# Projections of cross attention 1 moved ahead, a new start order in cross attention 0, and two element-wise passes of cross attention 3 on other engines

### Which function is being tuned?

```python
def _L1_xattn_ref(H, T, mask, Wq, Wk, Wv, Wo):      # layer 0: the same shape, with biases
    q = shape(H @ Wq, Lq) * dph ** (-0.5)           # 16 heads of 16
    k = shape(T @ Wk, Lkv)
    v = shape(T @ Wv, Lkv)
    scores = jnp.einsum('bhqd,bhkd->bhqk', q, k) + ext
    attn = jax.nn.softmax(scores.astype(jnp.float32), axis=-1)
    ...
def _L0_ffn_ref(...):                               # w1, a convolution over the rows, silu, quantised w2
    ...
def _focus(x, focusing_factor):                     # cross attention 3: on q and on k
    x = jnp.abs(jnp.where(x >= 0, x, 0.01 * x)) + 1e-6
    nrm = x.mean(axis=-1, keepdims=True)
    return jax.nn.softmax(jnp.log(x) * focusing_factor, axis=-1) * nrm
...
x = x + _L0_xattn_ref(_layernorm(x), ctx_1024, ...)
x = x + _L0_attn_ref(...)
x = x + _L0_ffn_ref(...)
x = x + _L1_xattn_ref(_layernorm(x), ctx_1024, ...)
...
x = x + _L3_xattn_ref(_layernorm(x), ctx_1024, ctx_1024, ...)
```

### What does the change do?

Cross attentions 0 and 1 get an order each. The first four K tiles and six of the eight first V chunks of cross attention 1 are issued within layer 0's feed forward, with their loads, the splits and two stacks. In cross attention 0 the loads of x and of small constants move to ScalarE's DMA queue, others later; the splits of the first keys are shared by VectorE and Pool; V chunks stand between row maxima; the queries go through DRAM in two halves. In cross attention 3 the leaky maximum is one Prelu pass with its row sum on ScalarE, with one table set named for the stage, and the scaling of the logarithms is on Pool. Cut to its core:

```diff
+def xattn_first(L):
+    if L:
+        yield ("QT",)
+        yield ("QF",)
+        yield ("ANYB",)
+        yield "QW", 0
+        yield "QW", 1
+        yield "V", 0, 3, None
+        yield "QR", 0
+        yield "V", 0, 7, None
+        yield "K", 1, 0
+        yield "QR", 1
+        yield "ST", 2
+        yield "ST", 3
+        between = {1: (("K", 1, 1),), 4: (("K", 1, 2), ("L", 0)), 7: (("K", 1, 3), ("L", 1)), 10: (("M", 0),)}
+        for n, r in enumerate([*rowmax(0), *rowmax(1)][:12]):
+            yield r
+            yield from between.get(n, ())
+        return
+    yield "K", 0, 0
+    yield ("QT",)
+    yield "K", 0, 1
+    yield "SPL", 0
+    yield ("QF",)
...
+    between = {1: (("V", 0, 5, None),), 3: (("K", 1, 1),), 4: (("V", 0, 2, None),), 6: (("K", 1, 2), ("ST", 2)),
+               7: (("V", 0, 6, None), ("L", 0)), 9: (("K", 1, 3), ("ST", 3)), 10: (("M", 0), ("V", 0, 3, None)),
+               11: (("V", 0, 7, None), ("L", 1))}
...
+        EARLY = [[("V", 0, 0, None), ("V", 0, 4, None), ("K", 0, 0)], [("K", 0, p) for p in range(1, 4)],
+                 [("V", 0, 1, None)], [("V", 0, 5, None)], [("V", 0, 2, None)], [("V", 0, 6, None)]]
         def l0f_pe():
+            xattn_pe(1, EARLY[0])
             turn_pe("h0f", XQ, (dv, "xq0"), dv, ac)
...
                 feat_pe(("f0", m), w1, m * 128, HT, 2, (ac, "hb", m))
-            ring = Ring(pair)
+            xattn_pe(1, EARLY[1])
+            ring = Ring(pair[0:2])
             for t in range(NT):
+                if t >= 2:
+                    xattn_pe(1, EARLY[t])
...
+            xattn_pe(1, EARLY[4])
             for m in range(8):
...
+            xattn_pe(1, EARLY[5])
             end(pe, "l0f")
         def l0f_act():
             after(ac, "l0a")
+            xattn_act(1, EARLY[0])
             turn_act("h0f", 1)
...
+            xattn_act(1, EARLY[1])
             ac.wait_ge(po, "whole")
             for t in range(NT):
                 ac.wait_ge(dv, "hqb", t)
                 ac.e.activation(HQ[:, t, :], hq1[:, t % 2, :], ACT.Identity, bias=whole, scale=1.0).then_inc(*ac.at("hq", t))
+                if t < 2:
+                    xattn_act(1, EARLY[t + 2])
...
+            vconst(1, 0)
+            vconst(1, 2)
+            for p in range(4):
+                split_pool(1, 0, p)
             end(po, "l0f")
...
         def l0x_act():
+            ac.e.dma_start(X[:, :, :], tiles(D["x"])).then_inc(*d_x.at())
+            ac.e.dma_start(idf[:, :], D["c_id"]).then_inc(*d_id.at())
...
         def l0x_sp
-            sp.e.dma_start(WK[:, 0:1536], D["c_msk"]).then_inc(*d_const.at())
...
         def l3x_dve
-                        dv.e.scalar_tensor_tensor(out=ax[:, j, :], in0=ax[:, j, :], scalar=1.0,
-                                                  in1=tile["p3", u, j // 2][:, (j % 2) * 256:(j % 2) * 256 + 256],
-                                                  op0=ALU.mult, op1=ALU.max, accum_out=sv[:, j:j + 1]).then_inc(*dv.at())
...
-                    dv.e.tensor_scalar(axf, axf, ff, -1.0, ALU.mult, ALU.mult).then_inc(*dv.at("n3", u))
...
         def l3x_act
-                    for j in range(2):
-                        ac.e.activation(AX3[u % 3][:, 2 * j:2 * j + 2, :].rearrange("p a b -> p (a b)"), tile["p3", u, j],
-                                        ACT.Copy, scale=-0.01).then_inc(*ac.at("c3", u, j))
+                    for j in range(NB):
+                        ac.e.activation(AX3[u % 3][:, j, :], tile["p3", u, j // 2][:, (j % 2) * 256:(j % 2) * 256 + 256],
+                                        ACT.Prelu, alpha=-0.01, accum_out=ST3[u % 5][:, j:j + 1]).then_inc(*ac.at())
...
-            ln_act("ln3x", ACT.Ln)
+            ln_act("ln3x")
+            ac.e.preload_act_table_set("natural_log_exp_and_others")
...
         def l3x_pool
+                    po.e.tensor_scalar(axf, axf, ff, -1.0, ALU.mult, ALU.mult).then_inc(*po.at("n3", u))
```

More of the change, by code:

```diff
@@ L105, in across, with rowmax, xattn_order @@
     return src.rearrange("(a n) -> a n", a=1).to_broadcast([128, n])
[L108 to L129, removed]
-        yield r
[L131 to L137, removed]
+def rowmax(s):
+    for n in range(8):
+        yield "R", s, n
+def xattn_first(L):
[22 more added lines that the diff above has]
+    yield ("QF",)
+    yield "SPL", 1
+    yield "K", 0, 2
+    yield "K", 0, 3
+    yield "QW", 0
+    yield "QW", 1
+    yield "SPL", 2
+    yield "SPL", 3
+    yield "QR", 0
+    yield "V", 0, 0, None
+    yield "ST", 0
+    yield "V", 0, 4, None
+    yield ("ANYT",)
+    yield "V", 0, 1, None
+    yield ("ANYB",)
+    yield "K", 1, 0
+    yield "QR", 1
+    yield "ST", 1
+    between = {1: (("V", 0, 5, None),), 3: (("K", 1, 1),), 4: (("V", 0, 2, None),), 6: (("K", 1, 2), ("ST", 2)),
+               7: (("V", 0, 6, None), ("L", 0)), 9: (("K", 1, 3), ("ST", 3)), 10: (("M", 0), ("V", 0, 3, None)),
+               11: (("V", 0, 7, None), ("L", 1))}
+    for n, r in enumerate([*rowmax(0), *rowmax(1)][:12]):
+        yield r
+        yield from between.get(n, ())
+def xattn_order(L):
+    yield from xattn_first(L)
     for s in range(32):
@@ L186, in build @@
         d_ks = [dma(f"ks{i}") for i in range(4)]
-        d_krows, d_qrows, d_qw, d_qs = dma("krows"), dma("qrows"), dma("qw"), dma("qs")
+        d_krows, d_qrows, d_id, d_ksu = dma("krows"), dma("qrows"), dma("id"), dma("ks0u")
+        d_qw, d_qs = [dma(f"qw{i}") for i in range(2)], [dma(f"qs{i}") for i in range(2)]
         d_exp = [dma(f"expert{i}") for i in range(11)]
@@ L580, in build @@
               {n: view(WB, 512 * i, 512, 2, 256) for i, n in enumerate("qkvo")}]
-        order = list(xattn_order())
+        order = [list(xattn_order(L)) for L in range(2)]
+        ahead = Ring([]), Ring([])
         def where(s):
@@ L601, in step_of, with xattn_pe @@
             return None if n < 2 else 4 * (n - 2) + p
-        def xattn_pe(L):
+        def xattn_pe(L, steps=None):
             W, d_wk, d_wv = XW[L], (d_k0, d_l1x)[L], (d_v0, d_l1x)[L]
-            single, pairs = Ring(bank[4:8]), Ring(pair[2:4])
+            single, pairs = ahead if L else (Ring(bank[0:4]), Ring(pair[2:4]))
             rr, sr = Ring(pair[0:2]), Ring(bank[4:7])
             pv = bank[7]
-            for o in order:
+            for o in steps or order[L]:
                 if o[0] == "K":
@@ L636, in xattn_pe @@
                     x.then_inc(*pe.at("V", L, bb, c))
-                elif o[0] == "Q":
-                    banks.banks, banks.i = bank[0:4], 0
+                elif o[0] == "QT":
+                    banks.banks, banks.i = bank[0:4], 2
+                    if L == 0:
+                        pe.wait_ge(d_id)
                     turn_pe(("xt", L), XN, (dv, ("xln", L)), dv, ac)
+                elif o[0] == "QF":
                     if L == 0:
[L641 to L648, removed]
                         pe.wait_ge(d_q0)
@@ L653, in xattn_pe @@
                         feat_pe(("xq", L, m), W["q"], m * 128, HT, 2, (dv, "xq", L, m))
+                elif o[0] == "ANYT" and L == 0:
+                    b = take(banks, "anyT", (dv, "anyT"))
+                    settle(b)
+                    pe.wait_ge(po, "ones")
+                    pe.wait_ge(dv, "anymin")
+                    pe.e.transpose(b.ap[0:1, 0:64], mn[0:64, 0:1], idf[0:64, 0:64]).then_inc(*pe.at("anyT"))
+                elif o[0] == "ANYB":
+                    if L == 0:
+                        b = take(banks, "anyB", (dv, "any"))
+                        settle(b)
+                        pe.wait_ge(dv, "anyflag")
+                        pe.e.matmul(b.ap[:, 0:2], onesf[0:1, :], mn[0:1, 6:8], start=True, stop=True).then_inc(
+                            *pe.at("anyB"))
                     banks.banks, banks.i = bank, 0
@@ L663, in xattn_pe @@
                         pe.wait_ge(d_qrows, L)
-                        pe.wait_ge(d_qs, L)
+                        if L == 0:
+                            pe.wait_ge(d_ksu)
+                    if s % 8 == 0:
+                        pe.wait_ge(d_qs[g % 2], L)
                     pe.wait_ge(d_ks[s % 4], L, s)
@@ L674, in xattn_pe @@
                     if s < 32:
+                        pe.wait_ge(dv, "idb")
                         pe.wait_ge(po, "nb", L, s)
@@ L720, in xattn_pe, with split_of, stack_half @@
                             x.then_inc(*pe.at("F", L, s, kt // 4))
+        def split_of(L, n, p):
+            return (po, "l", L, n, p) if n or L or p % 2 else (dv, "l", L, p)
+        def stack_half(e, signal, L, s, u):
+            for j, i in enumerate((0, 0, 0, 1, 1, 2)):
+                if s < 4 and j == 3:
+                    if L == 0:
+                        e.wait_ge(dv, "km", 0, 2)
+                    e.wait_ge(po, "km", L, 0, 3)
+                if s < 4 and j == 5:
+                    if L == 0:
+                        e.wait_ge(dv, "l", 0, 2)
+                    e.wait_ge(po, "l", L, 0, 3)
+                a = 64 * u + 16 * (s % 4)
```

(201 more changed lines are left out.)

51 lines of the change are left out of this document (24 added, 27 removed).

### What did one profiled run look like?

How to read it: one execution, slowest core, us unless ns; L and a number is a source line. 1 busy time by engine, 2 the same in 40 slices (tenths; PEclk the granted TensorE clock), 3 DMA queues, 4 the chain that set the end, 5 groups by cost and what they waited for, 6 DMA issues and landing times.

```text
span 2254.5 us, 36833 instructions
## 1 busy us (share of the span) xinstructions
PE 2012.7 (89%) x13543; PEld 1189.8 (53%) x13543; DVE 1423.1 (63%) x3498; ACT 1162.5 (52%) x2483; POOL 581.0 (26%) x887
## 2 busy tenths in 40 slices
PE   5999999998995799999999789998897678698999
PEld 2545554444463454555445455557555567564656
DVE  2577667776567277666788375431265899567563
ACT  2466566666353256666667561142152788254442
POOL 3132122212540422122220150000041244353342
PEclk8999999999996899999999989999999899889999
DMA  6455445560002645544643203233003232110110
GB/s 176 91 132 129 108 111 123 132 176 16 1 3 73 108 115 133 112 112 110 153 100 50 78 4 116 94 113 94 14 1 99 80 99 71 46 45 8 38 50 10
DMA packets 122547, 187.27 MB, mean 83 GB/s; under 512 B 22632, under 2 KB 70304, under 8 KB 122016
## 3 DMA queue, kind: packets, MB, share of 16 engines
q1 hardware_dynamic: 122368, 184.92, 33.0%
HBM read 131.86 MB, written 2.13 MB: 59 GB/s over the span
## 4 chain that ended last, share of the span: by engine, by line
PE 70%; DVE 17%; ACT 4%; SPq 3%; issue 2%; POOL 2%; DMA 2%; ACTq 0%; DVEq 0%; POOLq 0%
PE PS L716 10%; PE PS L698 10%; PE PS L667 9%; PE PS L310 7%; PE PS L634 5%; PE PS L622 4%; PE PS L318 4%; DVE WK L2112 3%; PE PS L1641 3%; PE PS L1666 3%; SPq L999 2%; PE PS L419 2%; PE PS L467 2%; PE PS L446 2%; ACT WK L518 2%
## 5 line engine op out<-in xcount | busy, mean ns | idle before, releaser
L772 DVE TENSOR_REDUCE WK<-PS 128x1 f32<-128x1024 f32 x512 | 609.2, 1221 | 307.7 <-PE PS L667 305.7
L878 ACT ACTIVATE WK<-PS 128x512 f32<-128x512 f32 x1024 | 542.3, 601 | 198.5 <-PE PS L698 192.5
L698 PE MATMUL PS<-WK 100*128 100x256 bf16 x2048 | 324.2, 275 | 6.5 <-ACT WK L878 6.0
L667 PE MATMUL PS<-WK 100*128 100x512 bf16 x1024 | 306.4, 383 | 5.9 <-DVE WK L772 3.7
L698 PEld LDWEIGHTS PS<-WK 100*128 100x128 bf16 x2048 | 167.9, 98 | 215.7 <-ACT WK L878 74.2
L716 PE MATMUL PS<-WK 128*32 128x256 f32 x3072 | 207.1, 386 | 0.0
L518 ACT ACTIVATE WK<-PS,WK 128x256 f32<-128x256 f32 (+1 forms) x320 | 140.3, 451 | 78.0 <-DVE WK L486 48.8
L940 POOL TENSOR_SCALAR WK<-WK 128x2 bf16<-128x2 f32 x64 | 12.4, 194 | 571.8 <-DVE WK L778 374.2
L544 POOL TENSOR_TENSOR WK<-WK 128x128 f32<-128x128 f32 (+1 forms) x128 | 64.8, 506 | 340.8 <-DVE WK L504 305.1
L716 PEld LDWEIGHTS PS<-WK 128*32 128x32 f32 x3072 | 80.6, 109 | 112.5 <-issue 78.0
L548 POOL TENSOR_TENSOR WK<-WK 128x512 f32<-128x512 f32 x96 | 99.8, 1039 | 74.0 <-DVE WK L501 56.0
(11 more groups left out here) (339 smaller groups left out, 3353.6 us busy)
## 6 DMA issues: line engine op xcount, KB each, us to landing
WK<-WK SPq DMA_DIRECT2D x768, 64.0 KB
WB<-in_ctxT SPq DMA_DIRECT2D x78, 512.0 KB, 4.8
WK<-in_ctxT SPq DMA_DIRECT2D x40, 512.0 KB, 3.9
WA<-in_ctxT SPq DMA_DIRECT2D x26, 512.0 KB, 4.7
WK<-in_ctx SPq DMA_DIRECT2D x8, 1024.0 KB, 5.6
WK<-in_ctx SPq DMA_DIRECT2D x16, 512.0 KB, 3.9
WK<-scratch_q SPq DMA_DIRECT2D x12, 256.0 KB, 8.0
WB<-in_L3f_qkv SPq DMA_DIRECT2D x2, 1536.0 KB, 6.2
```

What stands on the lines that cost most here:

```text
L667: x = pe.e.matmul(b.ap[:, u, :], QS[0:100, h, bb * 256 + q * 128:bb * 256 + (q + 1) * 128], KS[s % 4][0:100, c * 1024 + u * 512:c * 1024 + ...
L698: x = pe.e.matmul(b.ap[:, j * 256:j * 256 + 256], KS[s % 4][0:100, kt * 128:(kt + 1) * 128], QS[0:100, h, bb * 256:bb * 256 + 256], start= ...
L772: dv.e.tensor_reduce(mt[:, n:n + 1], tile["R", L, s, n].rearrange("p a b -> p (a b)"), AX, ALU.max).then_inc(*dv.at("R", L, s, n))
L878: ac.e.activation(PR[n % NPR], tile["S", L, s, i], ACT.Exp).then_inc(*ac.at("E", L, s, i))
```

### What were the times without the change?

| | value |
|---|---|
| median of three runs | 2254.64 us |
| profiled execution, its own time | 2255.93 us |
| its span | 2254.5 us |
| TensorE (PE) busy | 2012.7 us, 89% |
| VectorE (DVE) busy | 1423.1 us, 63% |
| ScalarE (ACT) busy | 1162.5 us, 52% |
| GpSimd (POOL) busy | 581.0 us, 26% |
| mean granted TensorE clock | 0.951 of full speed |
| chain that ended last | PE 70%, DVE 17%, ACT 4%, DMA and its queue 5%, POOL 2%, issue 2% |

### What did the forecast say?

Three changed stages each had their own limit, with VectorE pacing cross attention 3 before and TensorE after. Savings of 30 + 16 + 22 = 68 us gave 2187 us, range 2165 to 2218.

### What happened to the run time?

Change in run time: -3.6%.

The changed kernel takes 2176.5 us (median of four, 2175.3 to 2178.2) against 2255.4 us for the kernel before on the same chip. The ratio is 0.9643, with a 95% interval of 0.961 to 0.9676: 79 us less, where 68 were forecast. The profiled span went from 2254.5 to 2175.8 us, 78.7 us less.

The account below looks back on a forecast made before the run.

Parts of the forecast that it names:

- cross attention 3, forecast 22 us: Cross attention 3: VectorE relieved, TensorE bounds a unit at 9.0 us instead of 10.3; 17 x 1.3 = 22 us saved.
- The 9.0: Cross attention 3: unit time in us bounded by TensorE, 41.5/49.9 x 10.3 = 8.6, said 9.0 with its waits.
- a 1.31 us scaling and four 0.42 us maxima: Cross attention 3: work gone from VectorE, put at about 2.7 us.
- ScalarE's loss of its table loads: Cross attention 3: ScalarE gets four smaller passes for two and loses table loads; no size given.
- The start of cross attention 0, forecast 16 us: Cross attention 0's start: earlier x, split keys and values between maxima fill most of TensorE's hole; 16 us saved.
- Cross attention 1 and the feed forward, forecast 30 us: Cross attention 1: twelfth maximum 33 us earlier as matmuls move to the feed forward, less 3 us for evictions there.
- Later stages keep their length: Stages after the changed ones: condition of the 2187 us forecast, no change in their length.
- The forecast's way to a slower kernel: Feed forward stretched 25 us, Pool limiting cross attention 3 at 11.5 us a unit, no start gain: about 2270 us.

### Why was the prediction right, and where its terms were off?

The time lies in the range of 2165 to 2218 us, 10.5 us below the 2187 forecast. The sum was 68 us; measured 78.7, and no term had its size. That the sum came as near is in part luck: cross attention 3 gave 14 us more than forecast and the start 5 more, while cross attention 1 with the feed forward gave 7 less and the later stages lost 1.

- **The main cause: cross attention 3, forecast 22 us, measured 36.** The step said that VectorE paces the loop at 10.3 us a unit, and that TensorE would bound it at 9.0 once VectorE is relieved. VectorE did pace it and TensorE does bound it, but at 8.33 us, busy 58.30 of 58.30 us. The 9.0 came from TensorE's busy time before the change, 41.5 of 49.9 us, which gives 8.6, and 0.4 put on top for waits. With VectorE full, that busy time held more than its matmuls need: over seven whole units before the change it is 59.17 us, 8.45 a unit, and in the bounded loop it is 8.33, and there are no waits. 17 units at 1.98 us are 33.7 us; the rest of the 36 is in the stage's filling and draining. With only this stage changed in the kernel before, it took 2221.6 us against 2261.7 on the same chip. One sum of the step was off without changing the result: a 1.31 us scaling and four 0.42 us maxima are 3.0 us, not 2.7. VectorE's busy time fell from 10.28 to 7.52 us a unit, 2.76.
- **It takes the parts together.** The forecast put ScalarE's loss of its table loads beside the rest without a price. Taken alone on the kernel before, naming the set changed nothing (ratio 0.9992). With everything else done and the set not named, a unit took 9.39 us, bound by ScalarE, the stage 17.9 us more and the kernel 2198.6 us. With the scaling put back on VectorE a unit took 8.95 us, bound by VectorE. TensorE's 8.33 us is the floor under both.
- **The start of cross attention 0, forecast 16 us, measured 21.** The step took the 27 us in which TensorE sat idle as the pool of gain, and for the idle time it was near: up to the first scores TensorE sat idle for 30.5 us before (12.1 ahead of the first key tile, 18.4 from there on) and for 13.6 after (8.6 and 5.0), 16.9 less. What the step left out is the clock. With the same matmuls (239 and 238 records) TensorE's busy time from the first key tile on fell from 62.6 to 59.0 us, as the granted clock rose from 0.86 to 0.95; the eight projection matmuls of x alone went from 6.6 to 3.7 us. In four other kernels with the new start the first scores came at 71.0 to 71.8 us, a little ahead of the 72.6 here, and in two others with the old start at 93.2 and 93.3. No run had this start alone. The sharing of this term between order, queues and splits wasn't tried.
- **Cross attention 1 and the feed forward, forecast 30 us, measured 22.6.** With the early keys and values taken out of the feed forward the kernel took 2191.4 us, and the last scores came 17 us later: idle time of the feed forward was the right place for them. The other 5.5 us are the new order and its earlier loads. Three sizes were short, together by about the miss. The feed forward grew by 4.7 us, not 3. From its last product to the first row maximum it took 25.5 us, not 23.1, with 1.1 us of early value evictions on ScalarE between the normalisation and the transposed copy, and a 5.4 us read of the queries. And from the first maximum to the first scores it took 18.8 us, not 15 (21.9 before): the forecast priced this by VectorE alone, but key tiles of 1.87 us stand between the maxima in TensorE's queue, and TensorE had sat idle for 5.35 us, waiting for the queries. The granted clock was 0.55 in the 5.1 us behind that wait, near the lower of its two levels, and 0.86 over the 18.8 us; the first key tile took 3.2 us there.
- **What stretched the feed forward.** TensorE waited for the context chunks of the fourth key tile, which are loaded only after the first product; with that tile moved behind the second transposes, the part after the convolution shrank from 27.5 to 25.7 us, against 24.9 before the change. The 0.8 us that remain there are more than covered by two passes of VectorE that ran beside Pool's splits: 1.06 and 1.57 us in that run (0.99 and 1.57 in the changed kernel) instead of 0.69. The part up to the convolution's end grew from 34.0 to 36.1 us with three early steps ahead of it; which of them costs this wasn't tried.
- **"Later stages keep their length"** held to 1.1 us over all: 2.9 lost between cross attention 1 and cross attention 3, and 1.8 won at the end, both of the size by which the same instructions differ between executions.

The forecast's way to a slower kernel was a feed forward stretched by 25 us through ScalarE's evictions, Pool at 11.5 us a unit of cross attention 3, and no gain at the start. None came: the feed forward grew by 4.7 us, the start gave 21, and Pool is busy 5.3 us a unit, its new pass taking 1.12 us.

### What carries over to other kernels?

When one engine paces a loop and is relieved, price the next one by its own instructions back to back, not by its busy time in the slower loop, and then the third: here the unit took 8.33, 8.95 or 9.39 us, as TensorE, VectorE or ScalarE bound it, and a step that gains nothing alone (the table set) was a condition of the whole. Work of a later stage fits into an earlier one's idle engine even when the in-order queues make the earlier one a little longer; put each piece only behind loads that have surely landed. An idle hole that is filled can give more than its length, since the granted clock around it may rise; here that was about 3.5 of 20 us. Between latency-bound passes on two engines, price what stands in each queue between them, not the longer engine's sum.

### What did the runs show of the hardware?

Pool and VectorE slowed each other on some pairs of passes. In the feed forward after the change, in order of time (start us, us):

```profile
695.09 0.62 POOL L976 TENSOR_SCALAR WK<-WK 128x512 bf16<-128x512 f32 x1
695.26 0.99 DVE L1430 TENSOR_SCALAR WK<-WK 128x1024 f32<-128x1024 f32 x1
695.79 1.48 POOL L978 TENSOR_TENSOR WK<-WK 128x512 bf16<-128x512 f32 x1
...
698.66 0.62 POOL L976 TENSOR_SCALAR WK<-WK 128x512 bf16<-128x512 f32 x1
699.36 1.15 POOL L978 TENSOR_TENSOR WK<-WK 128x512 bf16<-128x512 f32 x1
699.49 1.57 DVE L1430 TENSOR_SCALAR WK<-WK 128x1024 f32<-128x1024 f32 x1
...
704.30 0.69 DVE L1430 TENSOR_SCALAR WK<-WK 128x1024 f32<-128x1024 f32 x1
```

VectorE's two slow passes began 0.17 and 0.13 us after a pass of Pool and ended 0.54 and 0.55 us behind its end, though Pool's passes were of 0.62 and 1.15 us; alone such a pass takes 0.69 us. Pool's pass that began while VectorE's was running took 1.48 us instead of 1.15. That looks like waiting rather than running at half speed. With all early keys, values and splits taken out of the feed forward, all four of these VectorE passes took 0.69 us. By the Trainium skill, SBUF — State Buffer, section Who interferes with whom, a VectorE pass in a two-port mode and a Pool pass that needs the shared ports exclude each other for a whole instruction, and the one that came first holds them; this trace agrees, but for 0.14 us of each slow pass that did not wait (0.69 against 0.55).

Attention 3 has the same instructions in all kernels and took different times with TensorE's granted clock. From the end of its first projections to the next stage's products it was 126.7 us at 0.91 before the change and 123.9 us at 0.93 after (1904.33 to 2028.21). In the changed kernel with the scaling of cross attention 3 back on VectorE it was 121.4 us (1909.59 to 2030.96), at 0.96. Differences of some microseconds between whole kernels can come from there alone.

```profile
1980.21:2106.92 126.71, 111.65 (x746) 71.23 (x744) 90.85 (x227) 67.17 (x239) 63.25 (x81) 0.91 0.02 4
```

```profile
1904.33:2028.21 123.88, 108.83 (x745) 69.61 (x744) 90.74 (x227) 67.17 (x239) 63.26 (x81) 0.93 0.02 4
```

```profile
1909.59:2030.96 121.37, 106.10 (x745) 67.91 (x743) 90.48 (x227) 67.22 (x239) 63.28 (x81) 0.96 0.02 4
```
